# A two-layer gated cross-attention kernel: the first attention's weights, row statistics and inversion move into the opening stage, VectorE's block-diagonal key pieces to the end of theirs, and three smaller edits

## The chip, the cores and the metric

The kernel runs on one core of a Trainium2 chip. The metric is device microseconds of one execution. A core has TensorE (PE; its weight loads are shown as PEld), VectorE (DVE), ScalarE (ACT), GpSimd (POOL) and SyncE (SP), which issues most DMAs. Each engine runs its own instructions in order and waits for the others on semaphores.

## The reference

`x` is 2 sequences of 1024 tokens by 256 channels (fp32), the context 2 by 154 by 256. Two layers follow each other, each an attention over the context and a feed-forward part, both added through a tanh gate:

- layer 0: `x += tanh(g) * Attn0(layernorm(x), ctx)` with 16 heads of 16 channels, then a mixture of 64 experts, 8 for each token;
- layer 1: the same attention, but only the 204 queries of each head with the largest mean cosine to the keys count (`top_k(mean(q_norm . k_norm), 1024 // 5)`), then a two-layer local-attention transformer.

Each attention is `softmax(q k^T / 4) v Wo`, with q from x, and k and v from the context.

## The kernel before, in words

Tokens lie in 16 tiles of 128. The program is a row of stages; each ends with a barrier of all engines, and the next begins behind it.

- `setup` loads x in two halves (one a sequence) and the gates.
- `project` (layer 0) loads the attention's weights, makes the row statistics of the 16 tiles (`row_statistics`, on VectorE) and from them the reciprocal deviations (`row_rstd`, a sum and a power on GpSimd), the keys and values, and then the queries in 4 blocks of 4 tiles: VectorE normalises a block (`normalise`), TensorE turns it (`by_channel`), ScalarE evicts, TensorE multiplies by Wq (`queries`), ScalarE evicts.
- The keys go into block-diagonal tiles, so that one product serves several heads: `kmain` for the first 128 keys and `krest` for the other 26. Both come in a high and a low part. VectorE makes the high part, between `normalise(1)` and `normalise(2)`, GpSimd the low one. A tile of `kmain` has a 128-column strip for each of the 8 heads in a row of channels; the products in `attend` read 2 heads of it at a time from 32 rows, so three quarters of each strip that is read by no product is zeros.
- `attend` (both layers) runs 16 steps, one a tile, and two more to drain. A step n holds the products of tile n's queries with `kmain` (scores, 24 products into `psS`), the transposition back of tile n-2's result, the products with `krest`, and for tile n-1 the turning of the exponentials (`weights`, evicted by ScalarE into `pT`), the products with the values (`values`, into the single bank `psO`) and tile n-2's output. VectorE takes maxima from `psS`, subtracts them, and in between divides tile n-2's result (`normalise` in that stage). ScalarE evicts `psO` (`cu`) before the transposition back.
- `turn` stands for `project` in layer 1. For each tile, VectorE adds up eight expert rows (`add_rows`, two additions), TensorE sums, ScalarE evicts the new x, VectorE takes the statistics; GpSimd computes the deviation and, at every second tile, one `block_diagonal`. After each 4 tiles come queries and cosines, and VectorE makes the block's rank (`rank_block`: a reciprocal and a product on 16 rows of a 32-row group). It stands in VectorE's order behind the statistics of tiles 8, 12 and 15. At the end VectorE draws the largest 204 values with 26 rounds of maximum and replacement.

The order on each engine is the order in the code. No scheduler moves anything.

Of the kernel before, what the change touches and what calls it, by code (L numbers as in the profile page):

```python
# [18 lines left out]
F32R = mybir.dt.float32r  # L19
# [3 lines left out]
ALU = mybir.AluOpType  # L23
# [3 lines left out]
P = 128  # L27
# [82 lines left out]
def setup(nc, keep, A):  # L110

    with ExitStack() as ctx:
# [4 lines left out]
        s_id = c.sem("id")  # L117
        block = ctx.enter_context(nc.Block())

        @block.sync  # L120
        def _(sp):
# [4 lines left out]
            sp.dma_start(raw[:, 2:4], row(A["g_ffn"]).to_broadcast([P, 2])).then_inc(s_g, 16)  # L126
            for b in range(B):
                sp.wait_ge(s_x[b], 16)

        @block.gpsimd  # L130
        def _(pool):
# [4 lines left out]
                               base=0, pattern=[[-1, P]], channel_multiplier=1).then_inc(s_id, 1)  # L136

# [57 lines left out]
def attention(nc, keep, A, layer, split, early=None, ahead=None, outs=None):  # L195
# [4 lines left out]
    with ExitStack() as ctx:  # L200
# [3 lines left out]
        kmain = [c.sb(n, [P, B, KC, HC, KMAIN], F32R) for n in ("kmain", "kmainl")]  # L204
# [3 lines left out]
        woT = ahead.woT if select else c.sb("woT", [P, KC, D])  # L208
# [3 lines left out]
        if select:  # L212
            turn(nc, keep, ahead, outs, layer, qT, kmain, krest, vmain, vrest, gbo, kept)
        else:
            project(nc, keep, A, pre, layer, qT, kmain, krest, vmain, vrest, woT, gbo)
# [3 lines left out]
def project(nc, keep, A, pre, layer, qT, kmain, krest, vmain, vrest, woT, gbo):  # L219
# [4 lines left out]
    with ExitStack() as ctx:  # L224
        c = Core(nc, ctx, f"pj{layer}")
        wqT = c.sb("wqT", [P, KC, D])
        wkT = c.sb("wkT", [P, KC, D])
        wvT = c.sb("wvT", [P, KC, D])
        ctxT = c.sb("ctxT", [P, KC, B * KEYS])
        bq = c.sb("bq", [P, KC])  # L230
        bk = c.sb("bk", [P, KC])
        bv = c.sb("bv", [P, D])
        bo = c.sb("bo", [P, D])
        kT = c.sb("kT", [P, KC, B * KEYS])
        kTs = [c.sb(n, [P, KC, B * KEYS], F32R) for n in ("kTh", "kTl")]
        hmask = c.sb("hmask", [P, HC])
        xn = c.sb("xn", [P, 2, BT, D])
# [33 lines left out]
        @block.sync  # L271
        def _(sp):
            sp.dma_start(wkT[:], A[pre + "WkT"].rearrange("(k p) n -> p k n", p=P)).then_inc(s_w, 16)
            sp.dma_start(wvT[:], A[pre + "WvT"].rearrange("(k p) n -> p k n", p=P)).then_inc(s_w, 16)
            sp.dma_start(ctxT[:], A["ctxT"].rearrange("(k p) n -> p k n", p=P)).then_inc(s_w, 16)
            sp.dma_start(bk[:], A[pre + "bk"].rearrange("(k p) -> p k", p=P),
                         allow_slow_non_contiguous=True).then_inc(s_w, 16)
            sp.dma_start(bq[:], A[pre + "bq"].rearrange("(k p) -> p k", p=P),
                         allow_slow_non_contiguous=True).then_inc(s_w, 16)
            sp.dma_start(bv[:], row(A[pre + "bv"]).to_broadcast([P, D])).then_inc(s_w, 16)  # L280
            sp.dma_start(wqT[:], A[pre + "WqT"].rearrange("(k p) n -> p k n", p=P)).then_inc(s_w, 16)
            sp.dma_start(woT[:], A[pre + "WoT"].rearrange("(k p) n -> p k n", p=P)).then_inc(s_wo, 16)
            sp.dma_start(bo[:], row(A[pre + "bo"]).to_broadcast([P, D])).then_inc(s_wo, 16)
            sp.wait_ge(s_wo, 32)

        @block.gpsimd
        def _(pool):
# [14 lines left out]
            for blk in range(1, NB):  # L302
                row_rstd(pool, keep, range(blk * BT, (blk + 1) * BT), s_mv, s_rs)
# [2546 lines left out]
```

## Time and profile before

| | us |
|---|---|
| median of 3 runs (1932.23 to 1933.66) | 1932.86 |
| the profiled execution's own time | 1933.89 |
| its span, first to last instruction | 1931.8 |
| TensorE / VectorE / ScalarE / GpSimd busy | 1625.6 / 1165.4 / 889.8 / 945.3 |

The profiled execution is 1.0 us above the median, and 2.1 us of it lie around the span. The stages of which the diff speaks run from 0 to 10.8 us (`setup`), to 61.7 (`project`), to 227 (`attend`, layer 0), and from 828.7 to 990 (`turn`) and to 1158.5 (`attend`, layer 1). Between them lie the router and the experts, after them the transformer. Busy shares are averages over stages with different limits, and idle time of an engine that nobody waits for costs nothing.

### The profile page before, as it was taken

The numbers are of one execution on the slowest core, as the hardware profiler recorded it, in microseconds if no ns is written. First come the engines' busy times: TensorE is split into PE (matmuls) and PEld (weight loads), VectorE is DVE, ScalarE is ACT, GpSimd is POOL, SyncE is SP. The second block draws the span as 40 slices with busy tenths as digits, with TensorE's granted clock in tenths as the row PEclk, the third lists the DMA queues.
The fourth block names the chain that finished last, engine by engine and source line by source line (L and its number), as shares of the span: only waits on it lengthen the run. The fifth ranks groups of instructions, "written<-read, shape, count | busy, mean of one in ns | idle before, by whom it ended". The sixth has DMA issues, their size and how long they took to land. (4 is left out here: it accounts for less than half of the span.)

```text
span 1931.8 us, 35551 instructions
## 1 busy us (share of the span) xinstructions
PE 1625.6 (84%) x11276; PEld 1240.7 (64%) x11277; DVE 1165.4 (60%) x3249; ACT 889.8 (46%) x2105; POOL 945.3 (49%) x967
## 2 busy tenths in 40 slices
PE   3799787799999999957239985899999989999985
PEld 2577534577667777634026663788888778788874
DVE  6488578333333333366768866777777767777752
ACT  1577431233333333313126653666666656666651
POOL 4234422577677777647011116654556444555430
PEclk8899898899999999978659996999999999999998
DMA  2244321286675548354020003000002020000001
GB/s 77 95 152 138 114 81 29 85 252 212 196 224 176 174 145 256 122 206 148 0 92 2 1 2 101 1 1 1 2 1 76 14 95 1 1 1 1 2 1 44
DMA packets 84963, 160.47 MB, mean 83 GB/s; under 512 B 19372, under 2 KB 61408, under 8 KB 81760
## 3 DMA queue, kind: packets, MB, share of 16 engines
q1 hardware_dynamic: 66016, 103.69, 17.0%
q0 software_dynamic: 18816, 55.07, 8.7%
q8 instruction: 77, 1.26, 0.3%
q14 instruction: 54, 0.44, 0.1%
HBM read 115.81 MB, written 42.81 MB: 82 GB/s over the span
## 5 line engine op out<-in xcount | busy, mean ns | idle before, releaser
L1855 PE MATMUL ex_psG<-dp_wgu,ex_xT 128*128 x672 | 244.1, 486 | 0.9 <-SPq L1785 0.7
L1898 DVE TENSOR_TENSOR ex_hd<-ex_sg,ex_psG 128x176 f32<-128x176 f32 x168 | 56.8, 338 | 279.4 <-ACT ex_sg L1885 279.4
L2263 POOL TENSOR_TENSOR tl_ta<-tl_ta,tl_tb 128x512 f32<-128x512 f32 x64 | 84.6, 1323 | 285.3 <-DVE tl_tb L2615 285.3
L1828 POOL DMA_INDIRECT moe_outs<-ex_yo,ex_idxs x168 | 165.9, 988 | 88.3 <-issue 53.4
L1822 POOL DMA_INDIRECT ex_xg<-moe_rows,ex_idxb x168 | 163.2, 971 | 52.1 <-issue 45.1
L1861 PE MATMUL ex_psD<-dp_wd,ex_hT 128*128 x672 | 172.6, 379 | 0.6 <-ACT ex_hT L1880 0.6
L1861 PEld LDWEIGHTS ex_psD<-dp_wd,ex_hT 128*128 128x128 f32 x672 | 127.6, 190 | 44.8 <-issue 0.8
L1855 PEld LDWEIGHTS ex_psG<-dp_wgu,ex_xT 128*128 128x128 f32 x672 | 114.3, 190 | 64.7 <-issue 15.0
L2503 ACT ACTIVATE tf_pm<-tf_pm,tl_nb,tl_rqk 128x256 f32<-128x256 f32 x256 | 151.0, 594 | 9.8 <-DVE tl_nb L2646 9.3
L1079 ACT ACTIVATE ad_pT<-ad_psT 128x512 f32<-128x512 f32 x160 | 92.0, 595 | 99.3 <-PE ad_psT L991 99.3
L2257 POOL TENSOR_TENSOR tf_pm<-tf_pm,tl_ri 128x1024 f32<-128x1024 f32 x64 | 126.1, 1989 | 4.1 <-DVE tl_ri L2653 4.1
L1885 ACT ACTIVATE ex_sg<-ex_psG 128x176 f32<-128x176 f32 x168 | 53.3, 317 | 161.0 <-PE ex_psG L1855 161.0
L1875 ACT ACTIVATE ex_xT<-ex_psX 128x256 f32<-128x256 f32 x168 | 64.4, 383 | 136.9 <-PE ex_psX L1842 136.1
L1136 DVE TENSOR_REDUCE ad_mx<-ad_psS 128x4 f32<-128x512 f32 x128 | 81.8, 684 | 70.2 <-PE ad_psS L956 70.2
L934 POOL TENSOR_TENSOR ad_xb<-keep_x_sb,at_gbo 128x256 f32<-128x256 f32 x32 | 23.3, 727 | 197.9 <-DVE keep_x_sb L1120 197.9
L104 PE MATMUL tl_psS<-tl_hnT,tf_w_hi 128*128 128x256 f32 (+1 forms) x384 | 112.5, 293 | 1.8 <-DVE tl_hnTl L2691 1.8
L2278 POOL TENSOR_TENSOR tl_rqk<-tl_sc,keep_minus_half 128x8 f32<-128x8 f32 x64 | 107.9, 1686 | 5.9 <-DVE tl_sc L2683 5.2
L106 PE MATMUL tl_psS<-tl_hnT,tf_w_lo 128*128 128x256 f32 (+1 forms) x384 | 109.8, 286 | 0.0
L105 PE MATMUL tl_psS<-tl_hnTl,tf_w_hi 128*128 128x256 f32 (+1 forms) x384 | 109.4, 285 | 0.0
L104 PE MATMUL tl_psA<-ea_wqkv_hi,tl_hT 128*128 128x512 f32 x192 | 84.8, 442 | 15.6 <-POOL tl_xm L2244 6.5
L2639 DVE CUSTOM_DVE_ANT_0 tf_pm<-tl_psS,tf_mask 128x256 f32<-128x256 f32 x256 | 93.0, 420 | 6.3 <-PE tl_psS L2423 6.3
L2363 PE MATMUL tl_psE<-tf_w,tf_hid 128*128 128x256 f32 (+1 forms) x384 | 95.0, 392 | 1.1 <-DVE tf_hid L2629 1.1
(411 smaller groups left out, 4493.1 us busy)
## 6 DMA issues: line engine op xcount, KB each, us to landing
dp_wgu<-L_ffn_guT SPq DMA_DIRECT2D x64, 352.0 KB
tu_rows<-moe_outs SPq DMA_DIRECT2D x16, 1024.0 KB
dp_wd<-L_ffn_dT SPq DMA_DIRECT2D x64, 176.0 KB
ad_raw<-tf_split SPq DMA_DIRECT2D x16, 426.5 KB
tfw_hi<-ad_high SPq DMA_DIRECT2D x16, 426.5 KB, 5.0
tfw_lo<-ad_low SPq DMA_DIRECT2D x16, 426.5 KB, 2.9
ea_wqkv_hi<-tfw_hi SPq DMA_DIRECT2D x2, 1536.0 KB, 6.3
ea_wqkv_lo<-tfw_lo SPq DMA_DIRECT2D x2, 1536.0 KB, 9.4
```

Source lines behind the costliest of these rows:

```text
L104: pe.matmul(out, ah, bh, start=(first and n == 0), stop=False)
L105: pe.matmul(out, ah, bl, start=False, stop=False)
L106: mm = pe.matmul(out, al, bh, start=False, stop=(last and n == len(parts) - 1))
L1822: pool.indirect_dma_start(out=xg[:, t.s, :], out_offset=None, in_=dp.rows, in_offset=bass.IndirectOffsetOnAxis(ap=idxb[:, t.s:t.s + 1], ax ...
L1828: pool.indirect_dma_start(out=dp.outs, out_offset=bass.IndirectOffsetOnAxis(ap=idxs[:, u.s:u.s + 1], axis=0), in_=yo[:, u.s, :], in_offset ...
L1855: mm = pe.matmul(psG[:, a.par, 0:2 * EI], xT[:, a.par, k, :], wgu[:, bass.ds(expert_a % RING, 1), k, :], start=(k == 0), stop=(k == KC - 1))
L1861: mm = pe.matmul(psD[:, d.par, 0:D], hT[:, d.par, k, :], wd[:, bass.ds(expert_d % RING, 1), k, :], start=(k == 0), stop=(k == 1))
L2257: pool.tensor_tensor(pm[:, p.s % 2, heads, :], pm[:, p.s % 2, heads, :], ri[:, p.s % 2, heads, None].to_broadcast([P, IC, 2 * P]), ALU.mul ...
L2278: pool.tensor_tensor(rqk[:, a.s % 2, heads], sc[:, heads], keep.power[:, 0:HEADS], ALU.pow).then_inc(s_rq, 1)
L2363: mm = pe.matmul(psE[:, t * D:(t + 1) * D], hid[0:n, k, t * P:(t + 1) * P], tf.w2[0:n, k, :], start=(k == 0), stop=(k == FC - 1))
L2503: ins = act.activation(pm[:, t.s % 2, s, :], pm[:, t.s % 2, s, :], ACT.Exp, bias=nb[:, s:s + 1], scale=rqk[:, t.s % 2, HEADS + s:HEADS + s ...
L2639: ins = dve.tensor_tensor_reduce(pm[:, a.s % 2, s, :], scores_of(s), mask, 1.0, 3 * MASKED, ALU.add, ALU.max, mx[:, s:s + 1])
```

## The change

- `setup` also issues the nine loads of the first attention's weights behind x and the gates, into the buffer `ahead` that layer 1 uses later; it makes the row statistics (8 tiles as soon as a half of x is there) and the reciprocal deviations (on 8 columns at a time). It waits for all of it at its end.
- `project` has no loads and no statistics any more. Its high block-diagonal pieces stand behind `normalise(3)` on VectorE.
- `kmain` holds 2 strips instead of 8: each row keeps only whether its head is the first or the second of a pair (`pmask`). An instruction that fills it writes 256 columns, not 1024.
- The ones beside the values are set by GpSimd, once for both sequences, and the value evictions take both sequences in one instruction.
- In `turn`, the four `rank_block`s become one reciprocal and one product on all 128 rows behind the loop; `ksel` and `qsel` are 32 columns wide, so that every row is written.
- In `attend`, the scores of tile n+1 stand in step n, behind the output product and ahead of the last products with the values; the products with `krest` stand ahead of the transposition back.

```diff
 def setup(nc, keep, A, ahead):
...
+            ahead.load(sp, A, "L0_xattn_", s_w)
             for b in range(B):
                 sp.wait_ge(s_x[b], 16)
+            sp.wait_ge(s_w, 16 * ahead.LOADS)
...
+            for b in range(B):
+                row_rstd(pool, keep, range(b * TB, (b + 1) * TB), s_mv, s_rs)
+        @block.vector
+        def _(dve):
+            for b in range(B):
+                dve.wait_ge(s_x[b], 16)
+                row_statistics(dve, keep, range(b * TB, (b + 1) * TB), s_st, s_mv)
...
-        kmain = [c.sb(n, [P, B, KC, HC, KMAIN], F32R) for n in ("kmain", "kmainl")]
+        kmain = [c.sb(n, [P, B, KC, 2, KMAIN], F32R) for n in ("kmain", "kmainl")]
...
+            dve.tensor_reduce(pmask[:], hmask[:].rearrange("p (g j) -> p j g", j=2), AX.X, ALU.add).then_inc(s_pm, 1)
...
             normalise(1)
-            dve.wait_ge(s_hm, 3)
-            block_diagonal(dve, 0)
             normalise(2)
             normalise(3)
+            dve.wait_ge(s_pm, 1)
+            block_diagonal(dve, 0)
...
-                if 0 <= i - 6 < NT and (i - 6) % BT == BT - 1:
-                    rank_block((i - 6) // BT)
+            dve.wait_ge(s_qn, NB)
+            dve.reciprocal(qn[:], qn[:]).then_inc(s_top, 1)
+            dve.wait_ge(s_top, 1)
+            dve.tensor_tensor(rank[:], psR[:, 0, :], qn[:], ALU.mult).then_inc(s_rk, 1)
...
                     if have2:
                         output()
+                    if n + 1 < NT:
+                        scores(n + 1)
                     values(3)
```

**VectorE in `project`**, from the value evictions on (`at_v*` values, `pj_xn` a normalised block, `at_k*` block-diagonal keys). Before, from the last of the evictions:

```order
L420 MEMSET at_vrest 26x4
L423 TENSOR_TENSOR pj_kTl<-pj_kT,pj_kTh 128x616
L397 TENSOR_SCALAR pj_xn<-keep_x_sb,keep_ln_mv,keep_ln_rstd 128x256 x4
L264 TENSOR_TENSOR at_kmain<-pj_kTh,pj_hmask 128x1024
L267 TENSOR_TENSOR at_krest<-pj_kTh,pj_hmask 128x8x26
...
L397 TENSOR_SCALAR pj_xn<-keep_x_sb,keep_ln_mv,keep_ln_rstd 128x256 x8
```

Now:

```order
L397 TENSOR_TENSOR at_vmain<-pj_psT,ah_all 128x32x16
L403 TENSOR_TENSOR at_vrest<-pj_psT,ah_all 26x8x16 x4
L409 TENSOR_TENSOR pj_kTl<-pj_kT,pj_kTh 128x616
L383 TENSOR_SCALAR pj_xn<-keep_x_sb,keep_ln_mv,keep_ln_rstd 128x256 x12
L269 TENSOR_TENSOR at_kmain<-pj_kTh,pj_pmask 128x256
L272 TENSOR_TENSOR at_krest<-pj_kTh,pj_hmask 128x8x26
```

The four pairs of key pieces stood between the blocks of `pj_xn` and now stand behind all of them; 20 instructions on the values have become 5.

**TensorE in `attend`, layer 0**, one step in its middle, from the turning of the exponentials (`ad_pm`) on. Before:

```order
L991 MATMUL ad_psT<-keep_ident,ad_pr 128x128 x4
L1008 MATMUL ad_psT<-at_woT,ad_cxT 128x256 x2
L1017 MATMUL ad_psO<-ad_pT,at_vmain 32x128 x4
L1037 MATMUL ad_psO<-ad_pT,at_vrest 128x128 x4
L956 MATMUL ad_psS<-at_kmain,ad_q 128x256 x4
...
L963 MATMUL ad_psO<-keep_ident,ad_cu 128x128 x4
L104 MATMUL ad_psS<-at_krest,ad_q 128x4x64
```

Now:

```order
L985 MATMUL ad_psT<-keep_ident,ad_pr 128x128 x4
L1002 MATMUL ad_psT<-ah_all,ad_cxT 128x256 x2
L947 MATMUL ad_psS<-at_kmain,ad_q 128x256 x4
...
L1011 MATMUL ad_psO<-ad_pT,at_vmain 32x128 x4
L1033 MATMUL ad_psO<-ad_pT,at_vrest 128x128 x4
L104 MATMUL ad_psS<-at_krest,ad_q 128x4x64
...
L964 MATMUL ad_psO<-keep_ident,ad_cu 128x128 x4
```

The scores (`at_kmain`) moved ahead of the last products with the values, and the six products with `at_krest` ahead of the transposition of `ad_cu`.

**VectorE in `turn`**, around the first rank block. Before:

```order
L769 BN_STATS keep_ln_st<-keep_x_sb 128x6
L772 BN_AGGR keep_ln_mv<-keep_ln_st 128x2
L777 RECIPROCAL tu_qn<-tu_qn 16x512
L779 TENSOR_TENSOR tu_rank<-tu_psR,tu_qn 16x512
L765 TENSOR_TENSOR tu_rows<-tu_rows 128x1024
```

Now, at the loop's end, the only place where it stands:

```order
L763 BN_STATS keep_ln_st<-keep_x_sb 128x6
L766 BN_AGGR keep_ln_mv<-keep_ln_st 128x2
L776 RECIPROCAL tu_qn<-tu_qn 128x512
L778 TENSOR_TENSOR tu_rank<-tu_psR,tu_qn 128x512
L782 MAX tu_top<-tu_rank 128x8
```

Inside the loop the next tile's additions (`tu_rows`) now follow each tile's statistics directly.

## Rows read from the trace of the kernel before

**Rows 1.** Windows: busy us (instructions) of PE, PEld, DVE, ACT, POOL; clock, DMA, GB/s
```profile
10.80:61.70 50.90, 29.65 (x112) 17.29 (x112) 30.32 (x79) 10.01 (x17) 23.06 (x24) 0.87 0.11 32
828.70:938.00 109.30, 69.94 (x244) 42.24 (x244) 71.46 (x107) 33.16 (x72) 58.25 (x79) 0.81 0.42 154
```

**Rows 2.** Timeline, opening: start us, us, engine line op out<-in xcount [idle <-releaser]
```profile
10.83 1.41 DVE L147 BATCH_NORM_STATS2 keep_ln_st<-keep_x_sb 128x6 f32<-128x256 f32 x4 [10.71 <-PEq L65]
16.86 0.36 DVE L150 BATCH_NORM_AGGREGATE keep_ln_mv<-keep_ln_st 128x2 f32<-128x6 f32 x4
18.62 3.81 PE L314 MATMUL pj_psQ<-pj_ctxT,pj_wkT 128*128 128x308 f32 x8 [18.62 <-DMA pj_wqT<-L_xattn_WqT]
```

**Rows 3.** The page's costliest groups, one of POOL
```profile
L2278 POOL TENSOR_TENSOR tl_rqk<-tl_sc,keep_minus_half 128x8 f32<-128x8 f32 x64 | 107.9, 1686 | 5.9 <-DVE tl_sc L2683 5.2
```

**Rows 4.** Timeline, second half of the projection stage
```profile
26.20 0.42 DVE L411 TENSOR_TENSOR at_vmain<-pj_psT,pj_bv 128x256 f32<-128x256 f32 x1 [2.67 <-PE pj_psT L325]
29.61 4.75 DVE L397 TENSOR_SCALAR pj_xn<-keep_x_sb,keep_ln_mv,keep_ln_rstd 128x256 f32<-128x256 f32 x4
32.27 1.94 POOL L264 TENSOR_TENSOR at_kmainl<-pj_kTl,pj_hmask 128x1024 fp32r<-128x1024 f32 x1
32.38 1.98 DVE L397 TENSOR_SCALAR pj_xn<-keep_x_sb,keep_ln_mv,keep_ln_rstd 128x256 f32<-128x256 f32 x1
46.01 1.97 PE L338 MATMUL pj_psT<-keep_ident,pj_xn 128*128 128x128 f32 x8 [4.99 <-DVE pj_xn L397]
59.73 1.27 ACT L376 ACTIVATE at_qT<-pj_psQ,pj_bq 128x512 f32<-128x512 f32 x2 [2.17 <-PE pj_psQ L348]
```

**Rows 5.** Timeline, VectorE: the same instruction in two successive steps of attend, layer 0
```profile
92.46 0.69 DVE L1136 TENSOR_REDUCE ad_mx<-ad_psS 128x4 f32<-128x512 f32 x1 [1.42 <-PE ad_psS L956]
101.73 0.69 DVE L1136 TENSOR_REDUCE ad_mx<-ad_psS 128x4 f32<-128x512 f32 x1 [1.42 <-PE ad_psS L956]
```

**Rows 6.** Timeline, TensorE: the last live step of layer 0 and the next
```profile
202.63 0.39 PE L956 MATMUL ad_psS<-at_kmain,ad_q 32*128 32x256 f32 x4
203.54 0.66 PE L963 MATMUL ad_psO<-keep_ident,ad_cu 128*128 128x128 f32 x4
203.95 0.37 PE L104 MATMUL ad_psS<-at_krest,ad_q 128*128 128x256 f32 x1
204.75 1.04 PE L991 MATMUL ad_psT<-keep_ident,ad_pm 128*128 128x128 f32 x8
210.81 1.16 PE L1037 MATMUL ad_psO<-ad_pT,at_vrest 128*128 128x128 f32 x8
212.65 0.66 PE L963 MATMUL ad_psO<-keep_ident,ad_cu 128*128 128x128 f32 x4 [0.69 <-ACT ad_cu L1057]
219.10 1.16 PE L1037 MATMUL ad_psO<-ad_pT,at_vrest 128*128 128x128 f32 x8
```

**Rows 7.** Timeline, VectorE: two successive steps of attend, layer 1
```profile
1030.28 1.89 DVE L1136 TENSOR_REDUCE ad_mx<-ad_psS 128x4 f32<-128x512 f32 x3 [1.43 <-PE ad_psS L956]
1039.77 0.69 DVE L1136 TENSOR_REDUCE ad_mx<-ad_psS 128x4 f32<-128x512 f32 x1 [1.42 <-PE ad_psS L956]
```

**Rows 8.** Timeline, turn: GpSimd and VectorE side by side
```profile
857.53 1.90 POOL L547 TENSOR_TENSOR at_kmain<-tu_kTh,tu_hmask 128x1024 fp32r<-128x1024 f32 x1
858.00 3.45 DVE L765 TENSOR_TENSOR tu_rows<-tu_rows 128x1024 f32<-128x1024 f32 x2
```

**Rows 9.** Timeline, VectorE in turn: row statistics, rank block, next rows
```profile
864.88 0.43 DVE L769 BATCH_NORM_STATS2 keep_ln_st<-keep_x_sb 128x6 f32<-128x256 f32 x1 [0.94 <-ACT keep_x_sb L666]
879.46 0.43 DVE L769 BATCH_NORM_STATS2 keep_ln_st<-keep_x_sb 128x6 f32<-128x256 f32 x1 [1.78 <-ACT keep_x_sb L666]
881.85 3.34 DVE L777 RECIPROCAL tu_qn<-tu_qn 16x512 f32<-16x512 f32 x1 [1.68 <-ACT tu_qn L698]
885.84 1.93 DVE L765 TENSOR_TENSOR tu_rows<-tu_rows 128x1024 f32<-128x1024 f32 x2
899.39 0.43 DVE L769 BATCH_NORM_STATS2 keep_ln_st<-keep_x_sb 128x6 f32<-128x256 f32 x1 [1.97 <-ACT keep_x_sb L666]
```

More of the change, by code:

```diff
@@ L107, in split_product, with setup @@
     return mm
-def setup(nc, keep, A):
+def setup(nc, keep, A, ahead):
     with ExitStack() as ctx:
@@ L214, in attention, with project @@
         else:
-            project(nc, keep, A, pre, layer, qT, kmain, krest, vmain, vrest, woT, gbo)
+            project(nc, keep, ahead, layer, qT, kmain, krest, vmain, vrest, gbo)
         attend(nc, keep, pre, layer, qT, kmain, krest, vmain, vrest, woT, gbo, kept, A, split, early)
-def project(nc, keep, A, pre, layer, qT, kmain, krest, vmain, vrest, woT, gbo):
+def project(nc, keep, ahead, layer, qT, kmain, krest, vmain, vrest, gbo):
     NB = 4
@@ L269, in block_diagonal @@
                                       hmask[:, :, None].to_broadcast([P, HC, KREST]), ALU.mult)
[L271 to L284, printed above, removed]
         @block.gpsimd
         def _(pool):
-            row_rstd(pool, keep, range(0, BT), s_mv, s_rs)
             pool.memset(hmask[:], 1.0).then_inc(s_hm, 1)
@@ L301, in _ @@
             pool.memset(vmain[:].rearrange("p b h d -> p (b h d)"), 0.0).then_inc(s_z, 1)
[L302 to L303 removed]
+            pool.wait_ge(s_z, 3)
+            pool.memset(vmain[:, :, :, ONE], 1.0).then_inc(s_z, 1)
+            for j in range(HB):
+                pool.wait_ge(s_z, 4 + j)
+                pool.memset(vrest[RW * j:RW * j + KREST, :, :, j, ONE], 1.0).then_inc(s_z, 1)
+            pool.wait_ge(s_z, 8)
+            pool.tensor_scalar(gbo[:], ahead.bo[:], keep.gates[:, layer:layer + 1], None, ALU.mult)
             pool.wait_ge(s_kp, 2)
+            pool.wait_ge(s_pm, 1)
             block_diagonal(pool, 1)
[L306 to L307 removed]
         @block.tensor
         def _(pe):
[L311 removed]
             for m in range(KC):
@@ L388, in _ @@
         def _(dve):
-            for blk in range(NB):
-                row_statistics(dve, keep, range(blk * BT, (blk + 1) * BT), s_st, s_mv)
             def normalise(blk):
-                dve.wait_ge(s_rs, 2 * blk + 2)
                 wait(dve, s_tr, blk - 1)
@@ L772, in statistics @@
                 dve.bn_aggr(keep.mv[:, n, :], keep.st[:, n, :]).then_inc(s_mv, 1)
-            def rank_block(blk):
-                rows = numerator(blk)
-                dve.wait_ge(s_qn, blk + 1)
-                dve.reciprocal(qn[rows, :], qn[rows, :]).then_inc(s_top, 1)
-                dve.wait_ge(s_top, blk + 1)
-                dve.tensor_tensor(rank[rows, :], psR[rows, 0, :], qn[rows, :], ALU.mult).then_inc(s_rk, 1)
-            for i in range(NT + 7):
+            for i in range(NT + 1):
                 if i < NT:
@@ L948, in step, with scores @@
                 _, _, n2, have2 = lagged(i, b, 2)
-                if not isinstance(i, int) or i < TB:
+                def scores(n):
+                    b = n % B
                     pe.wait_ge(s_q1, 2 * n + 2)
@@ L964, in step @@
                     mm.then_inc(s_tc, 1)
-                if not isinstance(i, int) or i < TB:
-                    wait(pe, s_sub, 5 * n)
-                    for m in range(KC):
-                        keys = [part[:, b, m].rearrange("p h w -> p (h w)") for part in krest]
-                        mm = split_product(pe, psS[:, NG, :].rearrange("p (g m x) -> p m g x", m=KC, x=2 * RW)[:, m],
-                                           [((q1[:, b, m, :], q1l[:, b, m, :]), keys)])
-                    mm.then_inc(s_s, 1)
                 a = (b - 1) % B
@@ L1043, in step @@
                     output()
+                if n == 0:
+                    scores(1)
             steps(pe, step, LAG)
```

141 lines of the change are left out of this document (74 added, 67 removed).

## The prediction

> **What bounds the kernel now.** I read the busy time by stretches first, then the chain of releases inside the stretches that the diff touches, then single steps by the timeline. In the projection stage no engine is busy for more than 30.32 of 50.90 us, and in `turn` none for more than 71.46 of 109.30 [rows 1]: both are chains in which the engines wait in turn, so what counts there is the work that stands in front of somebody's wait, not the sum of work. Three such places carry the forecast.
>
> In the opening, TensorE's first product starts at 18.62, released by the weights' loads, which are issued only after the barrier that ends the wait for x; the statistics start behind the same barrier, at 10.83 [rows 2].
>
> In the second half of `project`, TensorE waits 4.99 us for a normalised block up to 46.01 [rows 4]. VectorE makes the block-diagonal pieces before that block. The stage ends with ScalarE's last eviction, at 61.0 [rows 4].
>
> In `turn`, VectorE stands still for a rank block: from 879.46 plus its statistics (0.43, and an aggregation) it goes to ScalarE's roots, takes a 3.34 us reciprocal, and turns to the next tile's rows only at 885.84 [rows 9]. The same happens behind tile 12.
>
> `attend` has a repeated step: VectorE waits 1.42 us in each for the scores, from 92.46 to 101.73 a step is 9.27 us in layer 0 [rows 5], and 9.49 in layer 1 [rows 7].
>
> **The opening, part by part.** The sum is made against the profiled execution's 1933.9 us, 1.0 above the median of the runs shown.
>
> The nine loads go behind x on SyncE's queue. The statistics of 16 tiles take from 10.83 to 17.22, 6.4 us [rows 2]; half of them run while the second half of x is landing, so about 3.2 remain behind x. GpSimd's deviations come after them: a power on 8 columns takes 1.69 us [rows 3], with the sum ahead of it some 2.0. The barrier costs the same as now. So `project` starts at about 10.8 + 3.2 + 2.0 = 16.0, and its first product there instead of at 18.62: **-2.6**. The loads must be there by then. From the old stage's start to TensorE's release they took 7.8 us (10.8 to 18.6 [rows 2]); now they are issued before x has landed, and I take them as hidden under the 5.2 us of statistics and deviations plus the time since x's last byte. At worst they start when the old barrier fell and end at 18.6, and with the barrier behind them the first gain turns into a loss of about 0.8.
>
> The value evictions run from 26.20 and, with the low key part behind them, up to 29.61, 3.4 us for 21 instructions [rows 4]; 5 larger ones should take some 0.8 less (an estimate: 512 columns at the rate of the 0.42 us row, and four of about 0.3): **-0.8**. GpSimd's ones must be set first. They stand 4 us behind its zeros and are done while TensorE is in the key and value products.
>
> Then `normalise(1)`: four instructions take 4.75 us, and the last of them takes 1.98 us, from 32.38 to 34.36; GpSimd's 1024-column product runs from 32.27 to 34.21 [rows 4]. So the instruction ends 0.15 us behind GpSimd's, whose length sets its own. The first of the four starts ahead of GpSimd and is not held. With 256 columns GpSimd's product is about a quarter, 0.5 us. Three held instructions of 0.6 and a free one of about 0.4 make 2.2 to 2.4: **-2.4**. The Trainium skill, page "SBUF — State Buffer", section "Who interferes with whom", says that of VectorE and GpSimd the one that issues first gets the shared port pair for its whole instruction and the other fully blocks; the trace agrees (1.98 beside 1.94), and by that rule this term stands. If the slowdown were a rate, the four would stay at 4.75 and the term at nothing.
>
> The key pieces leave the place ahead of `normalise(2)`: TensorE's wait of 4.99 us goes, **-5.0**. They cost nothing at their new place. TensorE still has three blocks of queries ahead of it then, 46.01 to 59.73 in this trace [rows 4], and the pieces are 8 instructions, four of them cut to a quarter. Only if they ended after the last eviction would they show, with at most their own length. What is late next is TensorE itself, with products back to back.
>
> Opening in all: **-10.8**, between -5 (loads late, slowdown a rate) and -14 (TensorE also stays at its upper clock level through the queries; in this stretch 0.87 of it was granted [rows 1]).
>
> **`attend`.** The obvious reading is that VectorE's 1.42 us go, 28 times. I do not take it. The bank `psO` is single, so a circle runs through it: last products with the values, ScalarE's eviction, transposition, VectorE's division, the next products with the values. The step behind the last live one shows it alone, with neither scores nor `krest` in it: from 210.81 to 219.10, 8.29 us [rows 6]. Scores take 0.91 (202.63 to 203.54), `krest` 0.80 (203.95 to 204.75). Now the scores are hidden behind ScalarE's eviction, and `krest` lies on the circle: 9.27. Afterwards `krest` lies in the eviction's time. There TensorE has 0.69 us of waiting [rows 6], so about 0.1 sticks out, and the scores are on the circle: 8.29 + 0.91 + 0.1 = 9.3 at the most, 9.2 if `krest` fits. That is no change in layer 0 but for the ends, where one set of scores leaves the path at the start and one at the end: **-2**, between +2 and -4. VectorE's wait goes from the maxima to its division. In layer 1 the step is 9.49 because VectorE has one instruction more on its way from the scores to the values [rows 7]; the new circle goes through ScalarE's evictions instead and does not see it. So 9.25 there, 14 steps of 0.2 and an end of 1: **-4**, between 0 and -8.
>
> **`turn`.** The value evictions change as above, -0.8. GpSimd's 1024-column product of 1.90 us holds VectorE's pair of additions, 3.45 us beside it [rows 8] against 1.93 without [rows 9]. At a quarter of the length some 1.4 us come back each time, where VectorE sets the pace; I count this for two tiles of the first half, less what GpSimd's many small instructions still hold: -2. The rank blocks: with one in it, tile 8 to tile 12 takes 19.93 us (879.46 to 899.39); without, tile 4 to tile 8 takes 14.58 (864.88 to 879.46) [rows 9]. So VectorE's 5.7 us of standing still return 5.3, and TensorE's queries and cosines set the rest. Tile 15 is reached behind a second one: -11 for both. The last block's reciprocal and product keep their length: the 128-row forms have the same 512 columns. What follows them (roots, 26 rounds) is as before, and so is the chain ahead of them from tile 15's statistics. In all **-13.8**, between -5 (loads of the rows or GpSimd take the pace) and -18.
>
> **Sum.** 10.8 + 2 + 4 + 13.8 = 30.6 us off; 1932.9 - 30.6 = **1902**. About 0.2%, 3.9 us, can be told from no change.
>
> **Rivals.**
> 1. *The rank blocks were no loss.* Rows are loaded 4 tiles deep and GpSimd also works for each tile; if one of them needs the 4.3 us that a tile takes now, the 13 us of `turn` shrink to 1 or 2. For it: VectorE also waited 0.94 and 1.97 us for ScalarE [rows 9]. Against: the round without a rank block is 5.3 shorter. 1914.
> 2. *The loads come late.* They share the queue with x, and the whole stage now waits for all nine. The first term turns from -2.6 to +0.8: 1905.5.
> 3. *The wait for scores is all gain.* 28 steps of 1.42 instead of my 6: 1868. Against it: the 8.29 of the bare step.
> 4. *The other side: the scores, put ahead of the last value products in TensorE's order, wait for VectorE's subtractions of the same step, and the value products, the eviction and the next step wait behind them.* In 28 steps it eats all the rest from 25 / 28 = 0.9 us a step on, and at 2 us a step the time is 1964. Against: before, VectorE had all its work done 1.42 us before the scores ended [rows 5], so 0.5 before they could start, and the subtractions lie before its last two instructions.
>
> **How the numbers follow.** The forecast has 0.66 (its own range 1894 to 1911), rival 1 has 0.12, rival 2 0.12, rival 3 0.06, rival 4 0.04. The range 1888 to 1916 leaves out rivals 3 and 4 and the far ends of the first, under 2 in 10. All cases but rival 4 are faster; of its 0.04, 0.01 lies within 0.2% and 0.03 above.
>
> **What would show it.** First product of `project` at about 16; no wait for a normalised block of several us but one; the stage's end near 51 instead of 61.7. In `attend`, steps of 9.2 to 9.3 us in both layers, VectorE's wait of about 1 us now at the division, released by the transposition. In `turn`, tile 15's statistics some 13 us nearer to the stage's start, and rounds of 4 tiles of 14 to 15 us throughout. A step under 9 us in `attend`, or a `turn` that keeps its 109 us, would make the forecast wrong.

## The result, and the profile after

The changed kernel took **1899.53 us** at the median of 4 runs (1898.20 to 1906.83), the kernel before 1932.55 (1930.36 to 1933.66). That is 33.0 us less by the medians; the ratio, which is taken of the means, is 0.9838 with a 95% interval of 0.9812 to 0.9865, 26 to 36 us. The forecast was 1902, within 1888 to 1916. The profiled execution was the longest of the four, 1906.83 us with a span of 1905.1, and where its extra 7 us lie is part of the story. A second profiled execution of the same kernel (experiment 1), 1900.57 us, is therefore set beside it below.

The windows of the two chain stages (columns as in [rows 1]), first in the profiled execution of the changed kernel:

```profile
16.70:52.00 35.30, 29.35 (x112) 16.73 (x112) 15.76 (x33) 9.90 (x17) 10.79 (x21) 0.90 0.00 0
819.70:918.50 98.80, 69.64 (x244) 39.95 (x244) 54.78 (x87) 33.25 (x72) 51.05 (x84) 0.83 0.44 170
```

And in its second profiled execution:

```profile
16.80:50.40 33.60, 27.80 (x112) 15.92 (x112) 14.88 (x33) 9.97 (x18) 10.88 (x22) 0.90 0.00 0
817.60:911.70 94.10, 64.84 (x244) 38.42 (x244) 54.79 (x87) 33.30 (x72) 51.16 (x84) 0.88 0.47 179
```

`project` takes 33.6 to 35.3 us in place of 50.90 (it starts at 16.7 to 16.8 where it started at 10.8), and `turn`, to the end of the rank, 94.1 to 98.8 in place of 109.30 [rows 1]. VectorE's busy time in `project` is down from 30.32 to 15, in 33 instructions in place of 79 (some of that moved into the opening); TensorE's has not moved, 28 to 29. In `turn` the two executions of one and the same kernel differ by 4.7 us at a granted clock of 0.83 and 0.88.

The opening, timeline of the profiled execution, with the rows that answer to [rows 2, 4]:

```profile
11.04 0.45 SPq L206 DMA_DIRECT2D ah_all<-L_xattn_bo  x1
13.58 1.68 POOL L174 TENSOR_TENSOR keep_ln_rstd<-keep_ln_rstd,keep_minus_half 128x8 f32<-128x8 f32 x1
16.77 4.45 PE L305 MATMUL pj_psQ<-ah_all 128*128 128x308 f32 x8 [16.77 <-PEq L65]
28.33 6.03 DVE L383 TENSOR_SCALAR pj_xn<-keep_x_sb,keep_ln_mv,keep_ln_rstd 128x256 f32<-128x256 f32 x12
30.58 1.97 PE L329 MATMUL pj_psT<-keep_ident,pj_xn 128*128 128x128 f32 x8 [1.83 <-DVE pj_xn L383]
34.28 0.41 DVE L269 TENSOR_TENSOR at_kmain<-pj_kTh,pj_pmask 128x256 fp32r<-128x256 f32 x1
36.48 0.36 DVE L272 TENSOR_TENSOR at_krest<-pj_kTh,pj_hmask 128x208 fp32r<-128x208 f32 x1
37.78 1.04 PE L329 MATMUL pj_psT<-keep_ident,pj_xn 128*128 128x128 f32 x8
50.03 1.26 ACT L366 ACTIVATE at_qT<-pj_psQ,ah_all 128x512 f32<-128x512 f32 x2 [2.17 <-PE pj_psQ L339]
```

And what SyncE waited for up to 20 us (us in total, times, longest):

```profile
SPq L134 <- DMA ah_all<-L_xattn_bo: 4.3, 1, 4.3
```

GpSimd's second power ends at 15.26. The first product starts at 16.77, released by the barrier; but the barrier itself waited for a load. SyncE had issued the last of the nine at 11.5 and waited 4.3 us for it, to 15.8, 0.5 us behind the power. Of TensorE's two waits for a normalised block one is left, 1.83; the key pieces, 34.28 to 36.84, stand behind the blocks and nobody waits for them. ScalarE's last eviction starts at 50.03 in place of 59.73.

`attend`, VectorE, two successive steps in layer 0 and two in layer 1, answering to [rows 5, 7]:

```profile
92.56 0.26 DVE L1105 RECIPROCAL ad_rc<-ad_psO 128x16 f32<-128x16 f32 x1 [0.89 <-PE ad_psO L964]
101.78 0.26 DVE L1105 RECIPROCAL ad_rc<-ad_psO 128x16 f32<-128x16 f32 x1 [0.89 <-PE ad_psO L964]
...
1029.09 0.26 DVE L1105 RECIPROCAL ad_rc<-ad_psO 128x16 f32<-128x16 f32 x1 [0.89 <-PE ad_psO L964]
1038.30 0.26 DVE L1105 RECIPROCAL ad_rc<-ad_psO 128x16 f32<-128x16 f32 x1 [0.89 <-PE ad_psO L964]
```

A step is 9.22 us in layer 0 (it was 9.27) and 9.21 in layer 1 (9.49). VectorE's wait of 1.42 for the scores is gone; 0.89 stands at the division instead, released by the transposition into `psO`.

`turn`, the statistics of tiles 4, 8, 12 and 15 and the reciprocal of the rank (as [rows 9]):

```profile
852.66 0.42 DVE L763 BATCH_NORM_STATS2 keep_ln_st<-keep_x_sb 128x6 f32<-128x256 f32 x1
867.28 0.43 DVE L763 BATCH_NORM_STATS2 keep_ln_st<-keep_x_sb 128x6 f32<-128x256 f32 x1 [3.08 <-ACT keep_x_sb L660]
881.62 0.43 DVE L763 BATCH_NORM_STATS2 keep_ln_st<-keep_x_sb 128x6 f32<-128x256 f32 x1 [2.62 <-ACT keep_x_sb L660]
889.92 0.43 DVE L763 BATCH_NORM_STATS2 keep_ln_st<-keep_x_sb 128x6 f32<-128x256 f32 x1 [1.45 <-ACT keep_x_sb L660]
...
914.40 3.35 DVE L776 RECIPROCAL tu_qn<-tu_qn 128x512 f32<-128x512 f32 x1 [23.77 <-ACT tu_qn L691]
```

Both rounds of four tiles behind tile 4 take 14.3 to 14.6 us now; the round of 19.93 is gone.

### The profile page after: what moved, and what is told of

It is laid out like the page before. It is cut to its first block and busy times, and to the rows that moved or that the text cites. A ratio compares the mean times of both kernels' runs of the same rounds, so it can differ in the third digit from the quotient of the medians.

```text
span 1905.1 us, 35512 instructions
## 1 busy us (share of the span) xinstructions
PE 1626.7 (85%) x11276; PEld 1238.0 (65%) x11277; DVE 1141.6 (60%) x3215; ACT 892.0 (47%) x2105; POOL 930.1 (49%) x973
## 3 DMA queue, kind: packets, MB, share of 16 engines
q1 hardware_dynamic: 66016, 103.69, 16.8%
## 5 line engine op out<-in xcount | busy, mean ns | idle before, releaser
L104 PE MATMUL tl_psA<-ea_wqkv_hi,tl_hT 128*128 128x512 f32 x192 | 84.5, 440 | 15.3 <-POOL tl_xm L2242 6.5
```

Of the source, the lines that this page charges most:

```text
L104: pe.matmul(out, ah, bh, start=(first and n == 0), stop=False)
```

## The experiments

Experiment 1 is the changed kernel again, 2, 3, 4, 6 and 9 are one part of the change alone, 5 is the changed kernel with one part undone, and 7, 8 and 10 to 12 add something to it. All were timed beside the kernel before, at 1933.9 to 1934.7 us in these comparisons.

| run | median us | kernel before, us | ratio of means (95%) |
|---|---|---|---|
| 1 changed kernel again | 1899.66 | 1934.55 | 0.9824 (0.9811 to 0.9838) |
| 2 attend's order alone | 1927.73 | 1934.55 | 0.9967 (0.9955 to 0.9980) |
| 3 rank at the end alone | 1925.24 | 1934.55 | 0.9948 (0.9934 to 0.9961) |
| 4 opening alone | 1933.05 | 1934.55 | 0.9994 (0.9985 to 1.0003) |
| 5 changed, pieces at the old place | 1899.37 | 1933.96 | 0.9817 (0.9803 to 0.9830) |
| 6 packed keys, value evictions alone | 1917.66 | 1933.96 | 0.9915 (0.9901 to 0.9928) |
| 7 changed, 8 products in turn's tail | 1901.85 | 1933.96 | 0.9830 (0.9817 to 0.9844) |
| 8 changed, weights ahead of the context | 1899.44 | 1933.96 | 0.9819 (0.9806 to 0.9832) |
| 9 pieces at the new place alone | 1927.45 | 1933.85 | 0.9965 (0.9951 to 0.9978) |
| 10 changed, products in the opening | 1898.38 | 1933.85 | 0.9820 (0.9807 to 0.9834) |
| 11 as 8 and 10 together | 1898.80 | 1933.85 | 0.9812 (0.9799 to 0.9825) |
| 12 as 10, and 5 + 5 products in the tail | 1896.71 | 1934.65 | 0.9811 (0.9797 to 0.9824) |

From these runs' traces, the stretches that the forecast priced, in us. The opening is the time to `attend`'s first scores; tiles are counted by VectorE's statistics in `turn`; the tail runs from the last tile's statistics to the last reciprocal of the rank.

| run | opening | keys to tile 4 | 4 to 8 | 8 to 12 | 12 to 15 | tail |
|---|---|---|---|---|---|---|
| before | 64.0 | 31.7 | 14.58 | 19.93 | 14.26 | 20.35 |
| changed, first profile | 54.3 | 28.5 | 14.62 | 14.34 | 8.30 | 24.48 |
| 1 changed kernel again | 52.6 | 28.4 | 14.62 | 14.34 | 8.31 | 19.87 |
| 2 order alone | 66.0 | 31.7 | 14.59 | 19.96 | 14.28 | 20.36 |
| 3 rank alone | 65.5 | 31.8 | 14.59 | 15.07 | 9.08 | 20.33 |
| 4 opening alone | 63.5 | 31.8 | 14.58 | 20.01 | 14.29 | 20.37 |
| 5 pieces at the old place | 53.5 | 29.0 | 14.61 | 14.35 | 8.30 | 21.10 |
| 6 keys alone | 56.2 | 28.3 | 14.62 | 19.57 | 14.16 | 20.31 |
| 7 products in the tail | 53.0 | 28.7 | 14.62 | 14.34 | 8.30 | 21.46 |
| 8 weights ahead of the context | 53.6 | 28.9 | 14.62 | 14.34 | 8.31 | 21.09 |
| 9 place alone | 59.4 | 31.4 | 14.57 | 19.82 | 14.19 | 20.32 |
| 10 products in the opening | 50.0 | 28.8 | 14.62 | 14.34 | 8.31 | 21.09 |
| 11 as 8 and 10 together | 51.7 | 28.8 | 14.62 | 14.34 | 8.31 | 21.10 |
| 12 products in both | 51.0 | 28.6 | 14.61 | 14.35 | 8.30 | 18.76 |

Runs 2 and 3 leave the opening as it was, and it took 66.0 and 65.5 there, so openings are compared to within 2 us only. The tail has three lengths in the profiles of the changed kernel with nothing added to it there: 24.48, 19.87, and 21.1 in runs 5, 8, 10 and 11.

**1. The changed kernel again** (no edit).

> The changed kernel once more, nothing left out; its time is the yardstick for the others, and its trace a second look at where 1906.8 us (the profiled execution) and 1898 to 1900 us (the three others) part. Theory A, TensorE's clock: in the first profile the last queries of turn ran at the lower level, 6.53 us for 8 products instead of 3.60, and the cosines behind them 3.6 instead of 1.9, and that is some 4.5 of the 8 us. If the profiled execution now takes 1898 to 1900, they run at 3.6 to 3.7 us. Theory B, a transfer or another stage: the last queries take 6.5 us again at 1898 to 1900, and the 8 us are found elsewhere.

Five runs took 1898.76 to 1905.16. Windows of TensorE's last queries and last cosines in `turn`, in the first profile:

```profile
901.00:907.60 6.60, 6.53 (x8) 2.52 (x8) 0.00 (x0) 0.00 (x0) 0.00 (x0) 0.56 0.00 0
910.00:914.00 4.00, 3.60 (x8) 0.68 (x8) 0.00 (x0) 0.26 (x2) 0.00 (x0) 0.57 0.00 0
```

And in this one:

```profile
898.70:902.40 3.70, 3.66 (x8) 1.44 (x8) 0.00 (x0) 0.00 (x0) 0.00 (x0) 1.00 0.00 0
905.00:907.00 2.00, 1.91 (x8) 0.45 (x8) 0.00 (x0) 0.03 (x1) 0.00 (x0) 1.00 0.00 0
```

The column behind the five engines is the granted clock. The same eight products take 6.53 us at a granted clock of 0.56 and 3.70 at 1.00, the cosines behind them 3.60 and 1.91; the tail is 24.48 us long or 19.87. Theory A holds for 4.6 of the 6.4 us between the two spans; 1.7 more lie in the opening. Run 1 is the shortest tail, not the usual one: where the tail is 21.1, the last queries take 5.1 to 5.3 us at a granted clock of 0.70 to 0.72, and the cosines behind them 1.91, as here in run 5:

```profile
899.10:904.50 5.40, 5.28 (x8) 2.08 (x8) 0.00 (x0) 0.03 (x2) 0.00 (x0) 0.70 0.00 0
```

**2. `attend`'s order alone.** The scores as a function of the tile, called ahead of the last value products, and the products with `krest` ahead of the transposition, as in the change:

```diff
+                    if n + 1 < NT:
+                        scores(n + 1)
                     values(3)
```

> The kernel before with the new order of TensorE's work in attend alone (scores of the next tile ahead of the last value products), in both layers. Separate terms, as forecast: the circle through the one bank of the values sets the step, so 2 us come off in layer 0 and 4 in layer 1, 1926.5 against 1932.5. Rival (the wait for scores is all gain): 28 steps of 1.42 us, 1893. Rival (value products wait behind scores that wait for subtractions): slower than 1932.5.

6.8 us came off, with a step of 9.22 us in layer 0 and the 0.89 at the division, as in the changed kernel. The rival of 1893 is out, and so is the slower one. VectorE's reciprocal in two steps of this kernel, by the timeline:

```profile
95.40 0.26 DVE L1116 RECIPROCAL ad_rc<-ad_psO 128x16 f32<-128x16 f32 x1 [0.89 <-PE ad_psO L975]
104.61 0.26 DVE L1116 RECIPROCAL ad_rc<-ad_psO 128x16 f32<-128x16 f32 x1 [0.89 <-PE ad_psO L975]
```

**3. The rank at the end alone.**

```diff
-                if 0 <= i - 6 < NT and (i - 6) % BT == BT - 1:
-                    rank_block((i - 6) // BT)
+            dve.wait_ge(s_qn, NB)
+            dve.reciprocal(qn[:], qn[:]).then_inc(s_top, 1)
```

> The kernel before with the rank computed once for all four blocks at the end of turn, and nothing else changed. Separate terms, as forecast: VectorE no longer stands still at tiles 8 and 12, 11 us, 1921.5 against 1932.5. Rival (rows or GpSimd need the 4.3 us per tile anyway): 1 to 2 us, 1931. If TensorE's lower clock level in the tail belongs to this part, tile 15's statistics come 11 to 15 us earlier and the roots only 7 to 11.

9.3 us. The table shows where: 19.93 to 15.07 behind tile 8, 14.26 to 9.08 behind tile 12, together 10.0. The rival fell. The edit also takes away the waits of TensorE and ScalarE for an earlier block's rank, and the run does not part these from VectorE's standing still. The tail was 20.33, and 20.3 to 20.4 in all six profiles of the kernel before and of the single parts, so this part alone does not bring the longer tail, as far as one profile of each shows.

**4. The opening alone.** Loads, statistics and inversions moved; key pieces and evictions as before.

```diff
+            ahead.load(sp, A, "L0_xattn_", s_w)
...
+                row_statistics(dve, keep, range(b * TB, (b + 1) * TB), s_st, s_mv)
```

> The kernel before with the nine loads, the row statistics and the inversions of the first attention moved into the opening stage, and nothing else: the key pieces, the value evictions and their order stay as before. As forecast: the first product of project 2.6 us earlier and the rest behind it, 1930 against 1932.5. Rival (loads late): 1933.3. A third way, from the changed kernel's trace: the first product is earlier by 1.9, but the key and value products behind it take 8.9 us instead of 7.4, at TensorE's lower clock level, and 0.4 is left: 1932.

1.5 us by the medians, with an interval of the ratio that reaches 1.0003: not told from nothing by time alone, nor 2.6 from 0.4, as the interval goes from 2.9 us less to 0.6 more. In the traces, VectorE's eviction of the keys starts at 20.9 to 21.3 us in the six profiled executions that have the new opening as the change made it (the first profile, runs 1, 4, 5, 7 and 8), and at 22.5 to 23.7 in the five that have the old one (before, runs 2, 3, 6 and 9).

**5. The changed kernel with the pieces at their old place.**

```diff
             normalise(1)
+            dve.wait_ge(s_pm, 1)
+            block_diagonal(dve, 0)
             normalise(2)
             normalise(3)
-            dve.wait_ge(s_pm, 1)
-            block_diagonal(dve, 0)
```

> The changed kernel with VectorE's key pieces back at their old place, between the second and the third normalised block of project. As forecast (5.0 us of TensorE's wait stood for them): TensorE waits for a normalised block again, but only for the pieces' new length, which the changed kernel's trace gives as 34.28 to 36.84, 2.6 us, and at 37.78 TensorE came to that block by itself with some 1 us in hand; so the place alone should cost 0 to 2 us (1900 to 1902 against 1899.7), and most of the 5.0 would belong to the pieces' size. Rival (the place is what counts): 5 us, 1904.7.

No difference: 0.9817 against 0.9824. The pieces take 29.82 to 34.16 there, and TensorE is at its first queries until 37.1, so it comes to the next block without a wait. Timeline of this kernel, VectorE and TensorE:

```profile
27.71 2.19 DVE L383 TENSOR_SCALAR pj_xn<-keep_x_sb,keep_ln_mv,keep_ln_rstd 128x256 f32<-128x256 f32 x4
29.82 0.75 DVE L269 TENSOR_TENSOR at_kmain<-pj_kTh,pj_pmask 128x256 fp32r<-128x256 f32 x1
31.71 5.44 PE L339 MATMUL pj_psQ<-pj_xnT,ah_all 128*128 128x512 f32 x8
34.16 2.66 DVE L383 TENSOR_SCALAR pj_xn<-keep_x_sb,keep_ln_mv,keep_ln_rstd 128x256 f32<-128x256 f32 x8
36.98 1.04 PE L329 MATMUL pj_psT<-keep_ident,pj_xn 128*128 128x128 f32 x8
```

**6. Packed keys and merged value evictions alone.**

```diff
-                                      hmask[:, :, None].to_broadcast([P, HC, KMAIN]), ALU.mult)
+                                      pmask[:, :, None].to_broadcast([P, 2, KMAIN]), ALU.mult)
```

> The kernel before with the packed key pieces (2 columns of heads in place of 8) and the merged value evictions alone, in both stages; the pieces keep their place, loads, statistics, rank and score order are those of before. As forecast: 0.8 + 2.4 in the opening and 0.8 + 2 in turn, 6 us, 1928.5 against 1934.5. If the size of the pieces also takes the 5.0 us of TensorE's wait with it: 11 us, 1923.5. Rival (VectorE is slowed by GpSimd at a rate, not held for its length): 1.6, 1933.

16.3 us, beyond all three (the interval of the ratio is 14 to 19 us). The opening is 56.2 in place of 64.0 to 66.0, and `turn` to tile 4 is 3.3 shorter, 3.8 to its last reciprocal. That places 12 to 14 us; the trace has another 3.5 in the transformer (767.2 us in place of 770.7), which the edit does not touch and which took 767 to 772 in all these profiles. The first and the last of VectorE's pieces in the kernel before, with a product of GpSimd's beside them, by the timeline:

```profile
34.28 1.55 DVE L264 TENSOR_TENSOR at_kmain<-pj_kTh,pj_hmask 128x1024 fp32r<-128x1024 f32 x1
34.72 2.87 POOL L264 TENSOR_TENSOR at_kmainl<-pj_kTl,pj_hmask 128x1024 fp32r<-128x1024 f32 x1
35.76 2.06 DVE L267 TENSOR_TENSOR at_krest<-pj_kTh,pj_hmask 128x208 fp32r<-128x208 f32 x1
44.30 0.36 DVE L267 TENSOR_TENSOR at_krest<-pj_kTh,pj_hmask 128x208 fp32r<-128x208 f32 x1
```

And in this kernel, from the second normalised block on:

```profile
30.35 2.19 DVE L406 TENSOR_SCALAR pj_xn<-keep_x_sb,keep_ln_mv,keep_ln_rstd 128x256 f32<-128x256 f32 x4
32.46 0.75 DVE L266 TENSOR_TENSOR at_kmain<-pj_kTh,pj_pmask 128x256 fp32r<-128x256 f32 x1
36.71 0.36 DVE L269 TENSOR_TENSOR at_krest<-pj_kTh,pj_hmask 128x208 fp32r<-128x208 f32 x1
39.64 1.04 PE L347 MATMUL pj_psT<-keep_ident,pj_xn 128*128 128x128 f32 x8
```

From 34.28 to 44.58 they took 10.3 us, and 4.5 now, 32.46 to 37.00: a quarter of the columns, and the piece of 208 columns no longer held to 2.06 by a GpSimd product of 2.87. TensorE reaches the third block at 39.64 with no wait. So the size, with the 0.8 us or so of the value evictions, takes the 4.99 us away without the new place.

**7. Eight products that nobody reads, in the tail of `turn`.**

```diff
+            def filler(count):
+                pe.wait_ge(s_xe, NT)
+                for _ in range(count):
+                    pe.matmul(psC[:, 0, 0:D], gident[:], gident[:, None, :].to_broadcast([P, 2, P]),
+                              start=True, stop=True)
...
+                if i == NT:
+                    filler(FILL[0])
```

> The changed kernel with 8 more products on TensorE that nobody reads, in its idle 2.4 us ahead of the third block's cosines in turn; the result is the same. Theory A, TensorE's clock falls in that idle time and the last queries then take 3.7 us in some executions and 6.5 in others: no execution above 1900 any more, cosines of the third block at 1.9 us instead of 2.6 to 2.8, the median 1 us lower, 1898.5. Theory B, the spread of 1898 to 1906 comes from elsewhere: executions at 1905 remain, and the median is 1899.7 or above by what the products delay.

`FILL[0]` is 8; each of these fp32 products stands in the trace as two records, x16 here. It missed. They took 3.62 us in an idle time of 2.37, and the median is 2 us above the changed kernel's in run 1; executions of 1903 and 1905 us remained. In its profile the last queries took 3.70, but the clock fell later, and the last cosines took 3.4.

**8. The first weights ahead of the context's transposition.**

```diff
-                if have2:
-                    pe.wait_ge(s_cu, n2 + 1)
...
                 if have1:
                     weights(0)
+                if have2:
+                    pe.wait_ge(s_cu, n2 + 1)
```

> The changed kernel with one more exchange in attend: TensorE transposes the first group of weights ahead of the context's transposition, so that ScalarE's first eviction of weights need not be waited for. If TensorE's order of work around the one bank of the values sets the step (it waits 0.34 + 0.20 us a step for that eviction and 0.1 for the context's): 0.2 to 0.4 us off each of 28 steps, 1889 to 1894 against 1899.7. If VectorE is the bound now, or its wait for the transposition grows by the 0.5 us that is put ahead of it: no change, or up to 0.2 us a step more, 1905.

A step of layer 0 became 9.06 us, but the division's wait grew from 0.89 to 1.13 and TensorE waits 0.37 for the division; in layer 1 nothing changed (merging to the transformer's start 175.7 us against 175.6). The time is the changed kernel's by the medians. Layer 0's stretch, from its first scores to the router's first product, is 161.7 us in this trace and 161.8 in run 11's, in place of 163.1 to 164.1 in the other profiles of the changed kernel, so some 2 us are there that the times of whole executions do not show. One step of layer 0, VectorE's reciprocal and TensorE's first value products:

```profile
146.16 0.26 DVE L1106 RECIPROCAL ad_rc<-ad_psO 128x16 f32<-128x16 f32 x1 [1.13 <-PE ad_psO L1015]
146.93 0.43 PE L1006 MATMUL ad_psO<-ad_pT,at_vmain 128*32 128x128 f32 x8 [0.37 <-DVE ad_cx L1112]
```

**9. The full-size pieces at the new place alone.**

```diff
             normalise(1)
-            dve.wait_ge(s_hm, 3)
-            block_diagonal(dve, 0)
             normalise(2)
             normalise(3)
+            dve.wait_ge(s_hm, 3)
+            block_diagonal(dve, 0)
```

> The kernel before with VectorE's eight key pieces, at their full size, moved behind the last normalised block of project, and nothing else. The changed kernel with the small pieces back at the old place was as fast as without; the open question is whether the place alone would have taken the 4.99 us of TensorE's wait as well. If place and size are two ways to the same wait: 4 to 5 us, 1929.5 against 1934, with the pieces (10.3 us now) ending before TensorE's last queries. If the pieces at the end then hold up the stage, or VectorE is held by GpSimd's pieces at the new place too: 0 to 2 us, 1932 to 1934.

6.4 us. So the place alone takes the wait too, although VectorE's twelve normalising instructions take 11.45 us beside GpSimd's four products of 1.94 to 2.00; TensorE's first wait is longer, 4.23, its second is gone, and the pieces end at 48.1, while its last queries run to 55.1. Timeline of this kernel:

```profile
31.00 11.45 DVE L397 TENSOR_SCALAR pj_xn<-keep_x_sb,keep_ln_mv,keep_ln_rstd 128x256 f32<-128x256 f32 x12
35.80 1.97 PE L338 MATMUL pj_psT<-keep_ident,pj_xn 128*128 128x128 f32 x8 [4.23 <-DVE pj_xn L397]
42.37 1.21 DVE L264 TENSOR_TENSOR at_kmain<-pj_kTh,pj_hmask 128x1024 fp32r<-128x1024 f32 x1
42.89 1.04 PE L338 MATMUL pj_psT<-keep_ident,pj_xn 128*128 128x128 f32 x8
```

**10. Seven products that nobody reads, in the opening.**

```diff
+            pe.wait_ge(s_mv, TB)
+            for _ in range(7):
+                pe.matmul(psW[:, 0:2 * P], keep.ident[:], keep.ident[:, None, :].to_broadcast([P, 2, P]),
+                          start=True, stop=True)
```

> The changed kernel with 7 products on TensorE in the opening stage that nobody reads, behind the statistics of the first half of x, while TensorE has nothing else to do; the result is the same. Theory A, the key and value products and the first queries (4.0 to 4.5, 1.9 to 2.7 and 5.0 to 5.6 us) are slow because TensorE's clock is at its lower level after the idle opening: they take 2.2 to 2.6, 1.9 and 3.7 now, and 2 to 3 us come off, 1897. Theory B, VectorE's chain (first normalised block, key eviction, value evictions) sets the pace there: TensorE is faster and waits, 1899.7 as before.

The eight key products take 2.31 us in place of 4.45 and 4.00, and `attend` starts at 50.0 in place of 52.6 to 54.3. Runs 11 and 12, with the same products, start it at 51.7 and 51.0. Theory A holds for the opening. TensorE in this kernel: the added products (two records each), the key products and the first queries:

```profile
10.08 4.99 PE L130 MATMUL su_psW<-keep_ident 128*128 128x256 f32 x14 [10.08 <-DVE keep_ln_mv L173]
16.88 2.31 PE L314 MATMUL pj_psQ<-ah_all 128*128 128x308 f32 x8 [1.81 <-PEq L65]
29.50 4.17 PE L348 MATMUL pj_psQ<-pj_xnT,ah_all 128*128 128x512 f32 x8
```

The median is 1.3 us lower than in run 1, less than the two intervals tell apart.

**11. The edits of runs 8 and 10 together.**

> The changed kernel with the exchange in attend (first weights ahead of the context's transposition, 2.2 to 2.7 us in layer 0 by the profile of that run) and the products in the opening together, as a version that might beat both kernels. If both count: 1895. If neither does: 1899.5.

1898.8, against 1898.4 in run 10: the time does not tell what 8 adds to 10.

**12. The edits of runs 10 and 7, with 5 products in each of two idle times of the tail.**

```diff
+FILL = (5, 5)
...
+                if i == NT + 4:
+                    filler(FILL[1])
```

> The changed kernel with the 7 products in the opening stage, and in turn 5 products in each of the two idle times of 2.4 and 2.6 us ahead of the third and the fourth block's cosines (the 8 of the earlier run took 3.62 us and so held up the cosines by 1.2). Theory A: all products of turn's tail run at the upper level (last queries 3.6 to 3.7, last cosines 1.9), the roots come 85 us behind the keys' eviction in every execution, and with the 2.6 us of the opening the median is 1895 to 1896 and no execution is above 1900. Theory B: the executions spread over 1896 to 1902 as before and the median stays at 1898 to 1899.

The tail is 18.76 us, the shortest of all, at a granted clock of 0.99. Windows of this kernel, and TensorE's timeline with the added products at both ends:

```profile
885.00:907.00 22.00, 17.23 (x64) 8.69 (x62) 2.69 (x3) 9.27 (x18) 4.12 (x10) 0.99 0.00 0
```
```profile
889.41 2.32 PE L646 MATMUL tu_psC<-tu_gident 128*128 128x256 f32 x10
896.07 3.70 PE L625 MATMUL tu_psQ<-tu_xnT,ah_all 128*128 128x512 f32 x8 [0.47 <-ACT tu_xnT L693]
899.61 2.32 PE L646 MATMUL tu_psC<-tu_gident 128*128 128x256 f32 x10
```

The median, 1896.71, is the lowest, and four of the five runs (1894.32 to 1900.08) lie below all nine timed runs of the changed kernel. The spread did not shrink, so some of it comes from elsewhere, and the two intervals overlap: faster than the kernel before, not shown faster than the changed one.

## Why the forecast held, point by point

The four parts alone (runs 2, 3, 4 and 6) give 6.8 + 9.3 + 1.5 + 16.3 = 33.9 us, the whole 34.9 in the same comparison. So the parts other than the place add up, and the place adds nothing that shows. Each of these differences has an interval of some 2 to 2.6 us either way, so agreement to 1 us is more than the runs can show. One loss was in no term: the router, which no edit touches, took 128.6 to 129.4 us from its first product to the experts' first in all eight profiles of the changed kernel and its variants, and 127.1 to 127.9 in the six of the kernel before and of the single parts. About half of run 1's 2.0 us against before lies in its first 21 us, at a granted clock of 0.79 in place of 0.84; the cause stays open. The forecast's own steps:

- **First product at 16.0, -2.6:** 16.77 and 16.92. The sum took the loads as hidden, and they were not quite: the last one landed at 15.8, behind the powers' end at 15.26, and the barrier stands behind it. In the eight profiles of the changed kernel and its variants the last load came 0.3 to 0.8 us behind the powers, in run 4 with them. So rival 2 came in small: of the 0.8 us by which the first product missed 16.0, the load is about 0.5. By the eviction of the keys, some 2.2 us were gained over the executions with the old opening.
- **Value evictions, -0.8:** with the low key part behind them 2.5 us (25.80 to 28.33), before 3.4.
- **`normalise(1)`, -2.4:** four instructions in 2.19 us where the trace has them by themselves (runs 5 and 6), forecast 2.2 to 2.4, before 4.75. The Trainium skill, page "SBUF — State Buffer", section "Who interferes with whom", says that with VectorE in a two-port mode, the one of VectorE and GpSimd that issues first holds a shared port pair for its whole instruction and the other blocks. Run 9 agrees, with 11.45 us for twelve instructions beside four GpSimd products that last 7.8 together, against 6.03 beside the small ones.
- **The wait of 4.99, -5.0:** gone, but put down to the wrong edit. The forecast had the place take it and priced the size at 2.4 in the opening. Run 5 shows no gain of the place beside the small pieces, run 6 that the size takes the wait without the place, run 9 that the place would too. This is the step that failed: I priced the edits one behind the other, in the diff's order, and gave the whole wait to the one named for it. The sum stood because the wait was counted once.
- **Opening, -10.8:** 9.7 and 11.4 in the two profiles against the 64.0 of before, 11 to 13 against the 65.5 and 66.0 of runs 2 and 3. The far end of the bounds, -14, was TensorE at its upper level through the queries: run 10 has the key products there (2.31) and the first queries nearly (4.17, against 5.44 in run 5), and starts `attend` at 50.0.
- **`attend`, -2 and -4:** 6.8 for the order alone against the 6 forecast. Steps of 9.22 and 9.21 against 9.2 to 9.3 and 9.25; the wait at the division 0.89 against "about 1". From the merged rank to the transformer's first product, layer 1 fell from 180.5 to 175.6 us, 4.9; layer 0's stretch fell from 166.3 to 163.7, 2.6. The steps fit the circle through `psO`, 8.29 + 0.91 = 9.20; rival 3 would have been 34 us further down.
- **`turn`, -13.8:** 15.3 in run 1, from the eviction of the keys to the last reciprocal (100.8 to 85.5), 10.5 in the first profile, and 13.5 to 13.6 in runs 5, 8, 10 and 11, whose tail is the one seen most. To tile 4 it is 3.2 to 3.3 where I had 0.8 + 2; the rank blocks gave 10.0 alone and 11.5 with the small pieces beside them (5.59 + 5.96 us), where I had 11. The held additions of the round from 4 to 8 gave nothing: 14.62 against 14.58, with VectorE's wait for ScalarE up from 1.78 to 3.08. "The chain from tile 15's statistics as before" failed in the first profile, at 24.48 us against 20.35, missed by 0.7 at the 21.1 of four others, and held in run 1 at 19.87. The term's range took it in, but TensorE's clock was not among my reasons for it; that the 13.8 comes so near to the usual 13.5 is partly luck, as its parts were off both ways.

What stays open is what sets the level in the tail from one execution to the next, what slows the router, and the rest of the spread of 1894 to 1900 us in run 12, where the tail's clock was up.

## What to carry to other kernels

When two edits can remove the same wait, price each alone and both together; one of them may be free. A long instruction on GpSimd can hold the VectorE instruction beside it for its length (1.98 us beside 1.94 here, 2.06 beside 2.87), so the cheapest cure for a late VectorE chain can be a smaller GpSimd operand. In a stage that is a chain of waits TensorE's clock can fall, and then one kernel has several times (tails of 19.9, 21.1 and 24.5 us here): profile it more than once before explaining a few microseconds. And a product that a barrier releases can still be late because of a load: look at what the last engine at the barrier waited for.

## What the runs showed of the hardware

- The hold goes both ways. In the kernel before, GpSimd's product of 1024 columns took 2.87 us beside VectorE's of 1.55, and 1.94 in run 9, where VectorE's of the same shape took 1.21 without GpSimd.
- Behind an idle time of 2.4 us in `turn` the granted clock fell, for a stretch that differed from one execution to the next: the same eight queries took 6.53 us at 0.56, 5.1 to 5.3 at 0.70 to 0.72, or 3.70 at 1.00; with products added in both idle times (run 12) it stayed at 0.99. On that scale 0.5 is the lower of the two levels (1.2 GHz) and 1 the upper (2.4). In the opening the granted clock reads 1.00 in the first profile and in run 10 alike, while the key products take 4.45 and 2.31: there the level is read from the pace, not from the column.
- The 16 records of the eight added products (128x256) took 3.62 us at the upper level, 0.23 each, so an idle time of 2.4 us has room for ten, five products, as in run 12 (2.32 us).
